# The order of the gathers and scatters on GpSimd's queue in a two-layer modulated FFN

## The chip, the cores and the metric

The kernel runs on one core of one Trainium2 chip. The metric is the device time of one execution in microseconds, the median of several runs. The profile is of one further execution.

## The reference

The input `x` has 64 samples of 32 channels by 512 positions. Two layers each add a branch to `x`. The conditioning network, the routing and the weight mixing are computed once; what repeats for each sample is this (cut):

```python
# layer 0: a mix of channels per sample, then a linear map with a routed low-rank term
y = jnp.einsum('boi,bih->boh', agg_w, x) + agg_b[:, :, None]
base = jnp.einsum('bsi,oi->bso', y, W_org)
h = jnp.einsum('bsi,eir->bser', y, lora_down)
x = x + base + jnp.einsum('be,bser,ero->bso', coeffs, h, lora_up)
# layer 1: a grouped convolution, then a per-head FFN on permuted columns
z = lax.conv_general_dilated(x, weight, (1,), [(4, 4)], feature_group_count=4) + ctx + bias
t = z.reshape(b * l, 512)[:, perm].reshape(b * l, 16, 32)
t = gelu(einsum('bhd,hdm->bhm', t, up)); t = einsum('bhm,hmd->bhd', t, down)
x = x + t.reshape(b * l, 512)[:, argsort(perm)].reshape(b, l, 512)
```

The permutation `perm` of the 512 positions is known only at run time. The kernel reads the permuted rows with an indirect DMA (a gather) and adds the result back with an indirect DMA that accumulates (a scatter).

## The kernel before

The 64 samples are worked through in `NCH` = 8 chunks of 8 samples (256 tokens, two groups `g` of 128). All matmuls, copies and DMAs are written out by hand for each engine, in its own block; semaphores join them. Names to know, for a chunk `j`:

- TensorE (the block `tensor`) runs a software pipeline over chunks. While it does layer 0 of chunk `i`, it does the convolution of chunk `i-1` (`conv`, L694), the heads' first matmuls of chunks `i-2` and `i-1` (`up_fill`, L729) and the heads' second matmuls of chunk `i-2` (`down_fill`, L744).
- VectorE adds the bias to the convolution and writes `z` (L540). SyncE stores `z` to a table in DRAM, `ztab[j % 2]` (`store_z`, L216), and counts the landing in `s_zt[g]`. It also stores the transposed residual `x1T` to the output (L219, counted in `s_xo[g]`), loads the next `x`, and reshapes `x1` into `x1p` with four DMAs a group (`phases`, L205), which the convolution waits for.
- GpSimd issues, for each chunk, four gathers (`gather`, L301, tiles `t` = 0 to 3, from `ztab` into `gat`) and four scatters (`scatter`, L310, from `oT` into the output). A gather waits for the stored `z` of both groups and for TensorE to have read the earlier `gat` tile (`s_up`). A scatter waits for the copy that wrote its `oT` tile (`s_oe`).
- A chunk's `oT` has two halves `f` (tiles 0 and 1, tiles 2 and 3). ScalarE writes each half from PSUM (`out_tiles`, L413) and waits before it for the scatters of the chunk before (`s_so`). In the last chunk VectorE writes it a tile at a time (`last_tile`, L589), with the same wait.
- After a chunk's scatters GpSimd waits until they have landed, and steps the row numbers `isc` by one (L341).

On GpSimd's queue the work of chunk `j` stands as: the two scatters of the first half of chunk `j-1`, the four gathers of chunk `j`, the two scatters of the second half of chunk `j-1`, and the step. The loop does chunks 1 to 6. Behind it stands the tail: two scatters of chunk 6, the four gathers of chunk 7, two scatters of chunk 6, the four scatters of chunk 7.

Of the kernel before, what the change touches and what calls it, by code (L numbers as in the profile page):

```python
# [24 lines left out]
NG = 2  # L25
NCH = B // (BG * NG)
# [6 lines left out]
HT = H * DH // P  # L33
HPT = P // DH
TPF = BANK // TN
NF = HT // TPF
# [19 lines left out]
def adaln_ffn(nc, x, pack_a, pack_b, wK, Wt, down, up, upf, idx, out):  # L56
# [3 lines left out]
    with ctx:  # L60
        def sb(name, shape, dt=F32):
            return ctx.enter_context(nc.sbuf_tensor(name, shape, dt))

        def sem(name):
            return ctx.enter_context(nc.semaphore(name))
# [40 lines left out]
        index = sb("index", [P, H + H // HPB + HT], I32)  # L106
        ig = index[:, H + H // HPB:]
        isc = sb("isc", [P, HT], I32)
        isc_last = sb("isc_last", [P, HT], I32)
# [62 lines left out]
        s_xo = [sem(f"x1T_out{g}") for g in range(NG)]  # L172
# [4 lines left out]
        s_ix = sem("index_stepped")  # L177

        def before(eng, s, value):

            if not isinstance(value, int) or value > 0:
                eng.wait_ge(s, value)
# [100 lines left out]
        @block.gpsimd  # L283
        def _(pool):
            limit = pool.alloc_register("limit")
            freed = [pool.alloc_register(f"freed{f}") for f in range(NF)]
            SET = 2

            def value(v, register=limit):


                if isinstance(v, int):
                    return v
                pool.reg_mov(register, v)
                return register

            def gather(t, odd, free):
                pool.wait_ge(s_ix, SET)

                before(pool, s_up, free)  # L300
                pool.indirect_dma_start(  # L301
                    out=gat[:, t, :], out_offset=None, in_=ztab[odd],
                    in_offset=bass.IndirectOffsetOnAxis(ap=ig[:, t:t + 1], axis=0),
                ).then_inc(s_g[t], 16)

            def scatter(j, t, index=isc):
                ready = value(NF * (NCH - 1) + t + 1 if j is NCH - 1 else NF * j + t // TPF + 1)
                pool.wait_ge(s_ix, SET)
                pool.wait_ge(s_oe, ready)
                pool.indirect_dma_start(  # L310
                    out=out.rearrange("l (c t) -> (l c) t", t=TN),
                    out_offset=bass.IndirectOffsetOnAxis(ap=index[:, t:t + 1], axis=0),
                    in_=oT[:, t, :], in_offset=None, compute_op=ALU.add,
                ).then_inc(s_so[t], 16)

            def scatters(j, f):
                if f == 0:
                    pool.wait_ge(s_ix, SET)
                    for g in range(NG):
                        pool.wait_ge(s_xo[g], 16 * (j + 1))  # L320
                for t in range(TPF * f, TPF * f + TPF):
                    scatter(j, t)

            def chunk(j, odd):
                more = not isinstance(j, int) or j > 0
                if more:
                    scatters(j - 1, 0)
                free = [value(NF * (j - 1) + f + 1, freed[f]) for f in range(NF)]
                stored = value(16 * (j + 1))
                pool.wait_ge(s_ix, SET)  # L330
                for g in range(NG):
                    pool.wait_ge(s_zt[g], stored)
                for t in range(HT):
                    gather(t, odd, free[t // TPF])
                if more:
                    scatters(j - 1, 1)
                    done = value(16 * j)
                    pool.wait_ge(s_ix, SET)
                    for t in range(HT):
                        pool.wait_ge(s_so[t], done)  # L340
                    pool.tensor_scalar(isc[:, :], isc[:, :], 1.0, None, ALU.add).then_inc(s_ix, 1)  # L341
                    pool.wait_ge(s_ix, j + SET)

            pool.memset(mixer[:, :, :], 0.0).then_inc(s_mz, 1)
            pool.memset(x1p[:, :, :], 0.0).then_inc(s_pz, 1)
            pool.wait_ge(s_idx, 16)
            pool.wait_ge(s_mz, 1)
            pool.wait_ge(s_pz, 1)

            pool.tensor_scalar(isc_last[:, :], ig, float(NCH), float(NCH - 1), ALU.mult, ALU.add).then_inc(s_ix, 1)  # L350
            pool.wait_ge(s_ix, 1)
            pool.tensor_scalar(isc[:, :], ig, float(NCH), None, ALU.mult).then_inc(s_ix, 1)
            pool.wait_ge(s_ix, 2)
            chunk(0, 0)
            with pool.Fori(1, NCH - 1, 2) as j:
                chunk(j, 1)
                chunk(j + 1, 0)
            scatters(NCH - 2, 0)
            for g in range(NG):
                pool.wait_ge(s_zt[g], 16 * NCH)  # L360
            for t in range(HT):
                gather(t, 1, NF * (NCH - 2) + t // TPF + 1)
            scatters(NCH - 2, 1)
            for g in range(NG):
                pool.wait_ge(s_xo[g], 16 * NCH)
            for t in range(HT):
                scatter(NCH - 1, t, isc_last)


        @block.scalar  # L370
# [578 lines left out]
```

## Time and profile before

| what | us |
|---|---|
| runs | 293.26, 294.65, 295.09 (median 294.65) |
| the profiled execution, its device time | 294.79 |
| its span, first to last instruction | 292.9 |
| TensorE matmul busy | 263.4 (90%) |
| GpSimd busy | 87.2 (30%) |
| the 32 gathers on GpSimd | 31.4 |
| the 28 scatters of chunks 0 to 6 on GpSimd | 44.5 |

The span begins with a setup of some 45 us, then the chunks follow each other about every 30.4 us, and from about 257 us the pipeline runs empty. A DMA_INDIRECT row on POOL (GpSimd) is the time in which GpSimd prepares that DMA; the data moves afterwards, and "to landing" counts from the start of that row until the semaphore moves. SPq rows are SyncE issuing a DMA. The number in brackets at a row's end is the idle time of that engine ahead of the row, and what ended it; "issue" is idle time for which the profile shows no releaser.

### The profile page before, as it was taken

The page shows a single profiled execution, that of the slowest core. Times are in us where ns is not written, and L with a number is a line of the kernel's source. Part 1 is how long each engine was busy: PE and PEld are TensorE (multiplying, and loading weights), DVE is VectorE, ACT ScalarE, POOL GpSimd, SP SyncE. Part 2 cuts the span into 40 slices and gives each one's busy share as a digit, 9 for nine tenths or more (in the row PEclk, how much of TensorE's full clock was granted, in tenths as well). Part 3 has the DMA queues.
Part 4 walks back from the last instruction along what each step waited for, and adds up shares of the span by engine and source line. Part 5 has one row for each costly group of instructions (what it writes and reads, how often), then busy time and mean ns, then how long its engine had stood idle before and what let it go on. Part 6 is the DMA issues. An engine that isn't in the chain of part 4 may idle for free.

```text
span 292.9 us, 5293 instructions
## 1 busy us (share of the span) xinstructions
PE 263.4 (90%) x1989; PEld 212.4 (73%) x1989; DVE 94.5 (32%) x179; ACT 105.0 (36%) x187; POOL 87.2 (30%) x78
## 2 busy tenths in 40 slices
PE   2919999999999999999999999999999999897540
PEld 1408888988887888887898789779977897684110
DVE  1435348326322532243233522252216221010010
ACT  5511212311552176117611662157314741232330
POOL 4000000032015600670057004720463035404782
PEclk9995899999999999999999999999999999999875
DMA  6539541543147614741564345444364325535363
GB/s 212 208 124 225 151 195 36 131 141 92 34 112 161 117 30 125 154 100 35 142 116 111 61 107 106 145 72 107 87 156 79 78 47 140 97 82 114 90 72 38
DMA packets 39070, 32.43 MB, mean 111 GB/s; under 512 B 5514, under 2 KB 35082, under 8 KB 38546
## 3 DMA queue, kind: packets, MB, share of 16 engines
q1 hardware_dynamic: 32914, 23.88, 29.3%
q0 software_dynamic: 6144, 8.39, 17.7%
q8 instruction: 8, 0.13, 0.2%
q14 instruction: 4, 0.03, 0.0%
HBM read 15.20 MB, written 12.86 MB: 96 GB/s over the span
## 4 chain that ended last, share of the span: by engine, by line
PE 85%; DMA 6%; issue 2%; POOL 1%; DVE 1%; ACT 1%; POOLq 1%; SPq 0%; ACTq 0%; DVEq 0%
PE ps_a L694 15%; PE ps_b L707 11%; PE ps_b L709 10%; PE ps_b L708 10%; PE ps_up L729 6%; PE ps_a L707 6%; PE ps_a L662 6%; PE ps_a L708 5%; PE ps_a L709 5%; PE ps_dn L744 4%; DMA kern_tab<-kern 3%; PE ps_b L702 2%; POOL out_t L310 1%; DMA gat<-ztab,index 1%; DMA ztab<-z 1%
## 5 line engine op out<-in xcount | busy, mean ns | idle before, releaser
L310 POOL DMA_INDIRECT out_t<-oT,isc x28 | 44.5, 1589 | 101.3 <-ACT oT L413 94.9
L301 POOL DMA_INDIRECT gat<-ztab,index x32 | 31.4, 981 | 79.0 <-issue 77.8
L694 PEld LDWEIGHTS ps_a<-pb,x1p 128*128 128x128 f32 x384 | 44.6, 192 | 3.4 <-issue 2.8
L694 PE MATMUL ps_a<-pb,x1p 128*128 128x128 f32 x384 | 46.3, 277 | 0.0
L707 PE MATMUL ps_a<-y_h,dw_h 128*128 128x256 f32 x128 | 37.4, 292 | 0.0
L709 PE MATMUL ps_a<-y_h,dw_l 128*128 128x256 f32 x128 | 35.9, 280 | 0.0
L708 PE MATMUL ps_a<-y_l,dw_h 128*128 128x256 f32 x128 | 35.9, 280 | 0.0
L407 ACT ACTIVATE act<-ps_up 128x512 f32<-128x512 f32 x56 | 28.9, 604 | 13.4 <-PE ps_up L729 13.4
L384 ACT CAST y_h<-yf 128x512 fp32r<-128x512 f32 x16 | 9.9, 620 | 61.1 <-DVE yf L500 47.2
L707 PE MATMUL ps_b<-Wt_h,y_h 128*128 128x512 f32 x60 | 25.7, 429 | 1.2 <-DVE x L562 0.8
L562 DVE TENSOR_TENSOR x<-ps_b,xr 128x512 f32<-128x512 f32 x15 | 10.4, 692 | 47.9 <-PE ps_b L709 47.9
L707 PEld LDWEIGHTS ps_a<-y_h,dw_h 128*128 128x128 f32 x128 | 24.1, 189 | 2.1 <-issue 2.0
L548 DVE TENSOR_TENSOR hf<-ps_a,coefT 128x512 f32<-128x512 f32 x16 | 11.1, 692 | 43.6 <-PE ps_a L709 43.5
L707 PE MATMUL ps_b<-up_h,h_h 128*128 128x512 f32 x60 | 24.9, 414 | 0.0
L709 PE MATMUL ps_b<-Wt_h,y_l 128*128 128x512 f32 x60 | 24.3, 405 | 0.0
L708 PEld LDWEIGHTS ps_a<-y_l,dw_h 128*128 128x128 f32 x128 | 24.1, 189 | 0.0
L708 PE MATMUL ps_b<-Wt_l,y_h 128*128 128x512 f32 x60 | 24.1, 402 | 0.0
L709 PEld LDWEIGHTS ps_a<-y_h,dw_l 128*128 128x128 f32 x128 | 24.1, 188 | 0.0
L709 PE MATMUL ps_b<-up_h,h_l 128*128 128x512 f32 x60 | 23.5, 392 | 0.0
L708 PE MATMUL ps_b<-up_l,h_h 128*128 128x512 f32 x60 | 23.5, 391 | 0.0
L662 PE MATMUL ps_a<-mixer,xs 128*128 (+1 forms) x128 | 17.4, 295 | 6.5 <-DMA mixer<-kern_tab 6.5
L662 PEld LDWEIGHTS ps_a<-mixer,xs 128*128 128x128 f32 x128 | 17.1, 209 | 7.9 <-DMA mixer<-kern_tab 7.3
(112 smaller groups left out, 351.7 us busy)
## 6 DMA issues: line engine op xcount, KB each, us to landing
xs<-in_x SPq DMA_DIRECT2D x16, 256.0 KB, 3.7
x1p<-x SPq DMA_DIRECT2D x64, 64.0 KB, 2.2
ztab<-z SPq DMA_DIRECT2D x16, 256.0 KB, 2.6
out_t<-x1T SPq DMA_DIRECT2D x16, 256.0 KB, 3.1
stage_w<-in_down SPq DMA_DIRECT2D x1, 1024.0 KB, 7.0
stage_w<-in_Wt SPq DMA_DIRECT2D x1, 1024.0 KB, 8.9
stage_w<-in_up SPq DMA_DIRECT2D x1, 1024.0 KB, 7.9
conv_bias<-ctx_b_tab SPq DMA_DIRECT2D x1, 1024.0 KB, 4.8
```

Source lines behind the costliest of these rows:

```text
L301: pool.indirect_dma_start(out=gat[:, t, :], out_offset=None, in_=ztab[odd], in_offset=bass.IndirectOffsetOnAxis(ap=ig[:, t:t + 1], axis=0) ...
L310: pool.indirect_dma_start(out=out.rearrange("l (c t) -> (l c) t", t=TN), out_offset=bass.IndirectOffsetOnAxis(ap=index[:, t:t + 1], axis=0 ...
L407: sc.activation(act[:, f, q, :], ps_up[q][:, :], ACT.Gelu).then_inc(s_ga, 1)
L548: ve.tensor_tensor(hf[:, n, :, :].rearrange("p t (b o) -> p t b o", b=CB), bank[:, :].rearrange("p (t b o) -> p t b o", t=TPB, b=CB), by, ...
L562: ve.tensor_tensor(x1[:, g, :], bank[:, :], xr[:, g, :], ALU.add).then_inc(s_x1, 1)
L662: last = mm(ps_a[g][:, P * r:P * r + P], xs[:, g, P * r:P * r + P], mixer[:, i * NG + g, :], start=True, stop=True)
L694: last = mm(bank[:, P * b:P * b + P], x1p[:, BG * g + b, k:k + M], Bp("W3")[:, P * k:P * k + P], start=k == 0, stop=k == TAPB - 1)
L707: mm(dst, lh, rh, start=start, stop=False)
L708: mm(dst, lh, rl, start=False, stop=False)
L709: return mm(dst, ll, rh, start=False, stop=stop)
L729: last = mm(banks[q][:, at:at + TN], upf_s[rows, t, :], gat[rows, t, :], start=True, stop=True)
L744: last = mm(bank[DH * q:DH * q + DH, at:at + TN], Bp("dn")[:, DH * h:DH * h + DH], act[:, t // TPF, q, TN * (t % TPF):TN * (t % TPF) + TN] ...
```

## The change

GpSimd issues the four gathers of chunk `j` first and then all four scatters of chunk `j-1` in a row, in the chunks 1 to 6 and in the tail. The limits that the scatters wait for are put in registers once ahead of the four. Waits, tiles and data stay the same, and so do the other engines' instructions.

```diff
-            def scatter(j, t, index=isc):
-                ready = value(NF * (NCH - 1) + t + 1 if j is NCH - 1 else NF * j + t // TPF + 1)
+            def scatter(j, t, ready, index=isc):
                 pool.wait_ge(s_ix, SET)
                 pool.wait_ge(s_oe, ready)
...
-            def scatters(j, f):
-                if f == 0:
-                    pool.wait_ge(s_ix, SET)
-                    for g in range(NG):
-                        pool.wait_ge(s_xo[g], 16 * (j + 1))
-                for t in range(TPF * f, TPF * f + TPF):
-                    scatter(j, t)
+            def scatters(j):
+                copied = [value(NF * j + f + 1, freed[f]) for f in range(NF)]
+                base = value(16 * (j + 1))
+                pool.wait_ge(s_ix, SET)
+                for g in range(NG):
+                    pool.wait_ge(s_xo[g], base)
+                for t in range(HT):
+                    scatter(j, t, copied[t // TPF])
 
             def chunk(j, odd):
                 more = not isinstance(j, int) or j > 0
-                if more:
-                    scatters(j - 1, 0)
                 free = [value(NF * (j - 1) + f + 1, freed[f]) for f in range(NF)]
...
                 for t in range(HT):
                     gather(t, odd, free[t // TPF])
                 if more:
-                    scatters(j - 1, 1)
+                    scatters(j - 1)
                     done = value(16 * j)
...
-            scatters(NCH - 2, 0)
             for g in range(NG):
                 pool.wait_ge(s_zt[g], 16 * NCH)
             for t in range(HT):
                 gather(t, 1, NF * (NCH - 2) + t // TPF + 1)
-            scatters(NCH - 2, 1)
+            scatters(NCH - 2)
             for g in range(NG):
                 pool.wait_ge(s_xo[g], 16 * NCH)
             for t in range(HT):
-                scatter(NCH - 1, t, isc_last)
+                scatter(NCH - 1, t, NF * (NCH - 1) + t + 1, isc_last)
```

On GpSimd's queue the loop's body holds two chunks, an odd and an even one; this is the first of them before. `z_table` is the semaphore `s_zt`, `oT_copied` is `s_oe`, `heads_up` is `s_up`, `x1T_out` is `s_xo`, `scattered` is `s_so`.

```order
L320 REGISTER_ALU [waits index_stepped]
L294 ISA [waits x1T_out1,x1T_out0]
L310 DMA out_t<-oT,isc 4096x256 [waits oT_copied,index_stepped] x2
L294 ISA
L301 DMA gat<-ztab,index 128x256 [waits index_stepped,z_table1,heads_up,z_table0]
L301 DMA gat<-ztab,index 128x256 [waits heads_up,index_stepped] x3
L310 DMA out_t<-oT,isc 4096x256 [waits oT_copied,index_stepped] x2
L341 TENSOR_SCALAR isc<-isc 128x4 [waits scattered2,scattered1,scattered3,scattered0,index_stepped]
```

The same chunk of the loop on GpSimd's queue in the changed kernel:

```order
L294 ISA
L301 DMA gat<-ztab,index 128x256 [waits index_stepped,z_table1,heads_up,z_table0]
L301 DMA gat<-ztab,index 128x256 [waits heads_up,index_stepped] x3
L294 ISA
L309 DMA out_t<-oT,isc 4096x256 [waits index_stepped,x1T_out1,oT_copied,x1T_out0]
L309 DMA out_t<-oT,isc 4096x256 [waits oT_copied,index_stepped] x3
L339 TENSOR_SCALAR isc<-isc 128x4 [waits scattered2,scattered1,scattered3,scattered0,index_stepped]
```

Two scatters have moved from ahead of the four gathers to behind them. The wait for the stored `z` now stands at the head of the chunk, and every scatter of the chunk stands behind it.

GpSimd's tail before, behind the loop:

```order
L310 DMA out_t<-oT,isc 4096x256 [waits index_stepped,x1T_out1,oT_copied,x1T_out0]
L310 DMA out_t<-oT,isc 4096x256 [waits oT_copied,index_stepped]
L301 DMA gat<-ztab,index 128x256 [waits index_stepped,heads_up,z_table1,z_table0]
L301 DMA gat<-ztab,index 128x256 [waits heads_up,index_stepped] x3
L310 DMA out_t<-oT,isc 4096x256 [waits oT_copied,index_stepped] x2
L310 DMA out_t<-oT,isc_last 4096x256 [waits index_stepped,oT_copied,x1T_out1,x1T_out0]
L310 DMA out_t<-oT,isc_last 4096x256 [waits oT_copied,index_stepped] x3
```

GpSimd's tail in the changed kernel:

```order
L301 DMA gat<-ztab,index 128x256 [waits index_stepped,heads_up,z_table1,z_table0]
L301 DMA gat<-ztab,index 128x256 [waits heads_up,index_stepped] x3
L309 DMA out_t<-oT,isc 4096x256 [waits index_stepped,x1T_out1,oT_copied,x1T_out0]
L309 DMA out_t<-oT,isc 4096x256 [waits oT_copied,index_stepped] x3
L309 DMA out_t<-oT,isc_last 4096x256 [waits index_stepped,oT_copied,x1T_out1,x1T_out0]
L309 DMA out_t<-oT,isc_last 4096x256 [waits oT_copied,index_stepped] x3
```

The tail holds the same four gathers and eight scatters. Its first instruction waited for the copy of `oT`, and now waits for the stored `z`.

## Rows read from the trace of the kernel before

**Rows 1.** Page, part 1: engine, busy us, share, instructions
```profile
PE 263.4 (90%) x1989; PEld 212.4 (73%) x1989; DVE 94.5 (32%) x179; ACT 105.0 (36%) x187; POOL 87.2 (30%) x78
```

**Rows 2.** Waits of PE, 110 to 260 us: us in total, times, longest
```profile
PE ps_b L707 <- DVE x L562: 0.8, 1, 0.8
```

**Rows 3.** Timeline of POOL, chunk 2, a scatter of chunk 6: start us, us, what
```profile
116.73 1.58 POOL L310 DMA_INDIRECT out_t<-oT,isc  x1 [12.54 <-ACT oT L413]
...
122.42 1.04 POOL L301 DMA_INDIRECT gat<-ztab,index  x1 [2.23 <-issue]
...
127.54 1.63 POOL L310 DMA_INDIRECT out_t<-oT,isc  x1 [0.30 <-issue]
129.47 1.57 POOL L310 DMA_INDIRECT out_t<-oT,isc  x1 [0.30 <-issue]
133.73 0.40 POOL L341 TENSOR_SCALAR isc<-isc 128x4 int32<-128x4 int32 x1 [2.69 <-DMA out_t<-oT,isc]
...
249.45 1.63 POOL L310 DMA_INDIRECT out_t<-oT,isc  x1 [0.30 <-issue]
```

**Rows 4.** Timeline of SP: three of the stores of z, second group
```profile
88.44 0.51 SPq L216 DMA_DIRECT2D ztab<-z  x1
...
118.84 0.54 SPq L216 DMA_DIRECT2D ztab<-z  x1
...
265.51 0.51 SPq L216 DMA_DIRECT2D ztab<-z  x1
```

**Rows 5.** Timeline of POOL: the first gather behind the store at 88.44
```profile
92.25 1.02 POOL L301 DMA_INDIRECT gat<-ztab,index  x1 [2.32 <-issue]
```

**Rows 6.** Timeline of POOL, the tail
```profile
267.56 1.59 POOL L310 DMA_INDIRECT out_t<-oT,isc  x1 [11.41 <-ACT oT L413]
...
271.32 1.04 POOL L301 DMA_INDIRECT gat<-ztab,index  x1 [0.30 <-issue]
...
276.44 1.62 POOL L310 DMA_INDIRECT out_t<-oT,isc  x1 [0.30 <-issue]
278.36 1.56 POOL L310 DMA_INDIRECT out_t<-oT,isc  x1 [0.30 <-issue]
280.23 1.56 POOL L310 DMA_INDIRECT out_t<-oT,isc_last  x1 [0.30 <-DVE oT L589]
282.09 1.55 POOL L310 DMA_INDIRECT out_t<-oT,isc_last  x1 [0.30 <-issue]
...
285.80 1.55 POOL L310 DMA_INDIRECT out_t<-oT,isc_last  x1 [0.30 <-issue]
```

**Rows 7.** Timeline of ACT and DVE: writers of oT, one in the loop, the last
```profile
115.39 0.58 ACT L413 COPY oT<-ps_dn 128x512 f32<-128x512 f32 x1
...
282.48 0.42 DVE L589 COPY oT<-ps_up 128x256 f32<-128x256 f32 x1 [0.99 <-PE ps_up L744]
```

**Rows 8.** DMA to landing of the scatters: tile oT, whole span
```profile
DMA to landing us min/median/max: 3.6/3.9/5.4
```

**Rows 9.** Timeline of SP: x1p loads, a first group, the last second group
```profile
98.62 2.55 SPq L205 DMA_DIRECT2D x1p<-x  x4
...
258.37 2.48 SPq L205 DMA_DIRECT2D x1p<-x  x4
```

**Rows 10.** Tile x1p, windows 97 to 105 and 257 to 263
```profile
DMA to landing us min/median/max: 2.9/3.4/3.8
...
DMA to landing us min/median/max: 2.1/2.1/2.2
```

**Rows 11.** Timeline of PE: convolutions behind those loads
```profile
106.51 2.84 PE L694 MATMUL ps_a<-pb,x1p 128*128 128x128 f32 x24
...
261.74 2.94 PE L694 MATMUL ps_a<-pb,x1p 128*128 128x128 f32 x24
```

**Rows 12.** Windows: stretch, us, busy by engine, granted clock, DMA share, GB/s
```profile
89.00:92.00 3.00, 3.00 (x22) 2.78 (x21) 0.69 (x1) 0.40 (x1) 0.93 (x1) 1.00 0.98 212
...
284.00:286.00 2.00, 0.00 (x0) 0.00 (x0) 0.00 (x0) 0.00 (x0) 1.70 (x2) 0.50 0.71 66
```

## The prediction

> **What bounds the kernel now.** I read the page's busy times first, then the waits of TensorE, then GpSimd's timeline in the loop and in the tail. The page says TensorE: its matmuls are busy for 263.4 us, 90% of the span, GpSimd for 87.2 us, 30% [rows 1]. A busy matmul row doesn't prove a full engine, so the waits decide. Between 110 and 260 us, about five chunks, TensorE waited once for another engine, 0.8 us for VectorE's `x1`, and never for a gather or a DMA [rows 2]. So in the loop nothing on GpSimd sets the time.
>
> GpSimd's timeline in a chunk shows the old order: it stands idle until `oT` is copied, issues two scatters at 116.73, is idle again for 2.23 us, issues the gathers from 122.42 and the other two scatters from 127.54 [rows 3]. The 2.23 us is a wait for the stored `z`: SyncE issued that store at 118.84 [rows 4], 3.58 us ahead of the first gather. In chunk 1 the store at 88.44 and the gather at 92.25 are 3.81 us apart [rows 4, 5]. These are the extremes of the seven chunks in which GpSimd was free when `z` came, and their middle is 3.70 us.
>
> The tail is another stage. From 267.56 to the end of the last scatter at 285.80 + 1.55 = 287.35 GpSimd does twelve indirect DMAs with 0.30 us between any two [rows 6]. The reader is to see that the 0.30 is the same whether the row names "issue" or VectorE's copy as the releaser: GpSimd waits for nobody there. Its last scatter is also the last work in the span. So the tail's length is GpSimd's own 19.79 us, and its end is set by when that block may start.
>
> **The change in the loop.** Two scatters (1.58 us each with 0.30 behind, some 3.8 us together) go from ahead of the gathers to behind them. The gathers don't start earlier, since they waited for `z` and not for GpSimd. They don't start later either. The scatters and the step behind them end one pair later: the step at 133.73 goes to about 133.7 + 3.7 = 137.4 [rows 3]. Who waits for them? The same GpSimd, whose next duty is the next chunk's first gather, some 30.4 us behind 122.42, thus at 152.8: 15 us of cover. And ScalarE's copy into `oT`, which stands at 115.39 and so at 145.8 in the next chunk [rows 7]. The scatters of the first half would start at 127.54 and 129.47 and land 3.9 us later, 5.4 at the most [rows 8], by 134.9: 10.9 us of cover. Without that cover each microsecond would go to ScalarE and from there to TensorE's `down_fill`. With it the loop's edit costs nothing on these engines.
>
> The moved DMAs also count on the DMA engines. The first pair leaves a stretch in which the DMA share is 0.98 [rows 12], and comes into the stretch where `x1p` is loaded. Beside two scatters those loads take up to 3.8 us, alone 2.1 [rows 10]. The first group's loads are issued from 98.62 over 2.55 us [rows 9], so the last lands by about 100.6 + 3.8 = 104.4; the convolution that needs them starts at 106.51 [rows 11]. Cover 2.1 us at the least, so nothing. One place is tighter: the last chunk's second group, loaded from 258.37 for a convolution at 261.74, 3.37 us later [rows 9, 11]. Four scatters from 249.45 [rows 3] would start their fourth at 249.45 + 1.92 + 1.87 + 1.86 = 255.1 and land it near 259.0, so they still touch the first of these loads. Between 2.1 and 3.8 us for it, the cost lies between 0 and 3.8 - 3.37 = 0.43 us. I take 0, since most of the loads come after the scatters.
>
> **The change in the tail.** The block's first instruction was a scatter, free to go at 267.56 when `oT` was copied. Now it is the gather, which needs the `z` stored from 265.51. With 3.70 us (3.58 to 3.81) the gather starts at 269.21 (269.09 to 269.32), 1.65 us after the old start and 2.11 us ahead of the old gather at 271.32. Then, from [rows 6]:
> - four gathers: 276.44 - 271.32 = 5.12 us;
> - seven scatter steps: 1.92 (276.44 to 278.36), 1.87 (to 280.23) and five of 1.86, together 13.09 us;
> - the last scatter: 1.55 us.
>
> That is 19.76 us, the same work as before to 0.03. The end is 269.21 + 19.76 = 288.97 instead of 287.35: 1.62 us later. The two scatters used to fill the time in which `z` was on its way, and that fill is gone. The earlier gathers feed the heads 2.11 us sooner, which buys nothing, because their results queue behind all four scatters of chunk 6.
>
> The wait that is new on the path: the copy into tile `t` of `oT` needs scatter `t` of chunk 6 landed, and that scatter is now always four steps ahead of the one that sends the new contents, 1.92 + 1.87 + 1.86 + 1.86 = 7.51 us. Needed are 3.9 us to land [rows 8], 0.42 for the copy and 0.76 from a copy's end to its scatter (115.97 to 116.73) [rows 3, 7], together 5.1, or 6.6 with the longest landing. It holds. What follows the last scatter (5.55 us in the span, its landing above all) stays, with -0.3 to +1.5 us by the least and the longest landing.
>
> Sum against the profiled execution: 294.79 + 1.62 = 296.4 us. That execution is 0.14 above the median of the runs, so the forecast in terms of that median is 296.3 us.
>
> **A rule weighed against the rows.** The scatters' rows of 1.55 to 1.63 us with 0.30 between them say that preparing such a DMA fills GpSimd's queue [rows 6]. The Trainium skill, "DMA: Bandwidth & Descriptors", section "Anatomy of one DMA — SWDGE (gpsimd) path", calls the generation of descriptors small and puts most of a DMA's fixed cost into the confirmation of its last write. By that rule eight scatters in a row would hardly hold each other up, and the result would be the second rival's 292.7; the trace doesn't agree, at 1.86 us a step.
>
> **Rivals.**
> 1. *No change, 294.7.* The scatters leave the stretch of the `z` store, `z` lands sooner and the tail starts as early as before. For: the share of 0.98 there [rows 12]. Against: at that share 3.81 us passed from store to gather, beside another pair of scatters 3.58. To win back 1.62 us, 3.70 would have to become 2.08.
> 2. *Faster, 292.7.* GpSimd's rows are rough spans and not the bound; the heads' chain (gather, matmuls, gelu, copy, last scatter) sets the end, which moves with the gathers: 294.79 - 2.11 = 292.7. For: the profile names VectorE's copy as releaser of the scatter at 280.23 [rows 6]. Against: that gap is 0.30 like the others. VectorE's last copy ends at 282.90 [rows 7], by then at 280.79; with 0.76 its scatter could start at 281.55, while the queue reaches it at 269.21 + 5.12 + 13.09 = 287.42. The chain would decide only if a scatter step took (281.55 - 274.33) / 7 = 1.03 us or less, not 1.86.
> 3. *Slower, 298 or more.* Eight scatters in a row pile up on the DMA engines, their landing exceeds 7.51 - 0.42 - 0.76 = 6.3 us, and the last chunk's copies wait; each microsecond above is one at the end. For: landings of 5.4 us occur [rows 8]. Against: the tail's scatters keep the DMA engines 0.71 busy [rows 12], less than they could take. A landing of 8 us would give 296.4 + 1.7 = 298.1.
>
> **How the numbers follow.** The forecast gets 0.78, no change 0.10, faster 0.05, slower 0.07. A difference under 1%, 2.9 us, can't be told from no change in this kernel, whose runs lie between 293.26 and 295.09. The forecast is 0.55% slower and so within 1%, as are the first rival and most of the second (0.7% faster). Faster by over 1% keeps 0.02. Slower by over 1%, above 297.6, gets 0.08: most of the third rival, and the forecast with a long last landing (+1.5). The likeliest case alone runs from +1.2 (a short landing, an early gather) to +2.2 us (with the 0.43), 295.9 to 296.9; with the runs' scatter and the first rival the range is 294.5 to 297.8.
>
> **What would show it.** Right: TensorE waits between 110 and 260 us as before; the tail's first gather about 3.7 us behind the last `z` store, near 269.2; the same 0.30 us between its twelve rows; the last scatter ending near 289.0. Wrong: a gap ahead of a scatter of chunk 7 (third rival), gathers less than 3 us behind the store (first), scatter steps well under 1.86 us (second), or a wait of TensorE for `x1p` in the loop.

## The result

The changed kernel takes 296.35 us, the median of 13 runs (294.45 to 297.38); the kernel before takes 294.88 us in 13 runs (292.49 to 295.34). The ratio is 1.0059, with a 95% interval of 1.0032 to 1.0086: 0.9 to 2.5 us slower, 1.7 in the middle. The forecast was 296.3 us. The profiled execution took 296.02 us with a span of 294.1, against 294.79 and 292.9 before: 1.23 us more.

TensorE's waits in the loop first, the same view as [rows 2], of the changed kernel from 110 to 260 us:

```profile
PE ps_b L704 <- DVE x L559: 0.8, 1, 0.8
```

It is the same single wait of 0.8 us. GpSimd's timeline in the loop, the rows that answer to [rows 3]:

```profile
122.23 1.09 POOL L301 DMA_INDIRECT gat<-ztab,index  x1 [15.56 <-DMA ztab<-z]
...
127.41 1.63 POOL L309 DMA_INDIRECT out_t<-oT,isc  x1 [0.30 <-issue]
...
133.09 1.55 POOL L309 DMA_INDIRECT out_t<-oT,isc  x1 [0.30 <-issue]
137.00 0.22 POOL L339 TENSOR_SCALAR isc<-isc 128x4 int32<-128x4 int32 x1 [2.35 <-DMA out_t<-oT,isc]
152.65 1.09 POOL L301 DMA_INDIRECT gat<-ztab,index  x1 [15.43 <-DMA ztab<-z]
```

The gathers start 0.2 us sooner, the step 3.3 us later, and 15.43 us of idle time still lie behind it. The reader is to see that the same 0.30 stands between the rows as before, only their order has changed.

The tail is where the time went. The last store of `z` on SyncE's queue, and then GpSimd's timeline, which answers to [rows 6]:

```profile
265.39 0.51 SPq L216 DMA_DIRECT2D ztab<-z  x1
```

```profile
268.75 1.08 POOL L301 DMA_INDIRECT gat<-ztab,index  x1 [9.83 <-DMA ztab<-z]
270.14 0.98 POOL L301 DMA_INDIRECT gat<-ztab,index  x1 [0.31 <-issue]
...
273.93 1.63 POOL L309 DMA_INDIRECT out_t<-oT,isc  x1 [0.30 <-issue]
275.86 1.56 POOL L309 DMA_INDIRECT out_t<-oT,isc  x1 [0.30 <-issue]
...
281.45 1.55 POOL L309 DMA_INDIRECT out_t<-oT,isc_last  x1 [0.30 <-issue]
...
287.03 1.55 POOL L309 DMA_INDIRECT out_t<-oT,isc_last  x1 [0.31 <-issue]
```

The block starts at 268.75 instead of 267.56, and its first row is now released by the store of `z`, no longer by ScalarE's copy of `oT`. It runs with 0.30 or 0.31 us between any two rows for 19.83 us and ends at 288.58 instead of 287.35. The chain of waits, in its last part, tells the same (start, us, what):

```profile
265.39 2.57 DMA ztab<-z
...
268.75 0.37 POOL gat L301
...
273.93 1.63 POOL out_t L309
...
287.03 1.55 POOL out_t L309
```

It goes from the store of `z` straight into GpSimd's queue and stays there. VectorE's copies, which stood in this chain before, have left it. Their first two rows in VectorE's timeline, before and then in the changed kernel:

```profile
277.35 0.42 DVE L589 COPY oT<-ps_dn 128x256 f32<-128x256 f32 x1 [11.87 <-PE ps_dn L744]
279.62 0.42 DVE L589 COPY oT<-ps_up 128x256 f32<-128x256 f32 x1 [1.85 <-PE ps_up L744]
```

```profile
278.00 0.42 DVE L586 COPY oT<-ps_dn 128x256 f32<-128x256 f32 x1 [12.63 <-DMA out_t<-oT,isc]
279.77 0.42 DVE L586 COPY oT<-ps_up 128x256 f32<-128x256 f32 x1 [1.35 <-DMA out_t<-oT,isc]
```

The new wait is there: a copy now waits for the landing of a scatter of chunk 6. But the copy ends at 278.42 and its scatter comes to the head of the queue at 281.45, so the wait costs nothing. The rows before also show that the copy had no real place in the old chain: the scatter at 280.23 [rows 6] needs the first copy, done at 277.77, and the profile named the second, done at 280.04.

### The profile page after: what moved, and what is told of

Read it like the earlier page. It is cut to its first block, busy times and chain, and to the rows that moved or that the text cites. A ratio compares the mean times of both kernels' runs of the same rounds, so it can differ in the third digit from the quotient of the medians.

```text
span 294.1 us, 5269 instructions
## 1 busy us (share of the span) xinstructions
PE 261.5 (89%) x1989; PEld 211.0 (72%) x1989; DVE 94.4 (32%) x179; ACT 105.0 (36%) x187; POOL 86.7 (29%) x78
## 4 chain that ended last, share of the span: by engine, by line
PE 82%; DMA 6%; issue 4%; POOL 3%; DVE 1%; ACT 1%; POOLq 1%; SPq 1%; ACTq 0%; DVEq 0%
PE ps_a L691 15%; PE ps_b L704 11%; PE ps_b L706 10%; PE ps_b L705 10%; PE ps_a L704 6%; PE ps_a L706 5%; PE ps_a L705 5%; PE ps_up L726 5%; PE ps_a L659 4%; PE ps_dn L741 4%; DMA kern_tab<-kern 3%; POOL out_t L309 3%; PE ps_b L699 2%; DMA mix_bias<-kern_b_tab 2%; DMA ztab<-z 1%
```

## The experiments

The runs of one kernel spread over as much as 3 us. In the twelve profiles the differences outside the tail arise in the setup: the first gather of chunk 0 starts at 61.18 us at the earliest (e7) and at 64.40 at the latest (e8), and from there to the start of chunk 7's first `z` store pass 198.44 to 198.49 us in every one, whichever order the loop has. So each profile is also read on a scale of its own, from the start of that store (261.18 us before, 261.06 after) to the end of the last scatter. I call it the tail.

| kernel | tail, us | against before | ratio of the times (95%) |
|---|---|---|---|
| before | 26.17 | | |
| changed | 27.52 | +1.35 | 1.0059 (1.0032 to 1.0086) |
| e1, loop alone | 26.24 | +0.07 | 1.0000 (0.9976 to 1.0025) |
| e2, tail alone | 27.51 | +1.34 | 1.0046 (1.0020 to 1.0071) |
| e4, one scatter first | 26.16 | -0.01 | 0.9985 (0.9961 to 1.0010) |
| e7, two scatters left out | 23.78 | -2.39 | 0.9905 (0.9869 to 0.9942) |
| e3, four scatters first | 29.60 | +3.43 | 1.0127 (1.0083 to 1.0171) |
| e5, before with early `oT` | 25.14 | -1.03 | 0.9962 (0.9938 to 0.9986) |
| e6, changed with early `oT` | 28.48 | +2.31 | 1.0072 (1.0047 to 1.0096) |
| e8, three first, early `oT` | 25.05 | -1.12 | 0.9960 (0.9941 to 0.9980) |
| e9, as e8, more fillers | 23.53 | -2.64 | 0.9895 (0.9860 to 0.9931) |
| e10, as e5, more fillers | 25.33 | -0.84 | 0.9975 (0.9951 to 0.9999) |

**The two halves of the change.** e1 takes the changed kernel and gives it the old tail:

```diff
...
+            for t in range(2):
+                scatter(NCH - 2, t, NF * (NCH - 2) + t // TPF + 1)
             for g in range(NG):
                 pool.wait_ge(s_zt[g], 16 * NCH)
             for t in range(HT):
                 gather(t, 1, NF * (NCH - 2) + t // TPF + 1)
-            scatters(NCH - 2)
+            for t in range(2, HT):
+                scatter(NCH - 2, t, NF * (NCH - 2) + t // TPF + 1)
```

> The loop in the new order, the tail in the old one (two scatters, four gathers, six scatters). Theory (the tail alone costs): same time as the kernel before, within 0.5 us; the tail's first scatter near 267.5 and its last scatter ending near 287.3, as before. Rival (the loop's moved scatters cost, through x1p or the landing of chunk 5's scatters): 1 to 1.7 us slower than before, with the tail starting that much later.

Its time is that of the kernel before, ratio 1.0000 with some 0.7 us to either side, and its tail 0.07 us from it. Its loop, from chunk 0's first gather to chunk 7's first `z` store, takes 198.46 us (63.31 to 261.77) against 198.45 (62.73 to 261.18). The loop's part costs nothing that can be measured.

e2 takes the kernel before and gives it the new tail alone:

```diff
-            scatters(NCH - 2, 0)
             for g in range(NG):
                 pool.wait_ge(s_zt[g], 16 * NCH)
             for t in range(HT):
                 gather(t, 1, NF * (NCH - 2) + t // TPF + 1)
+            scatters(NCH - 2, 0)
             scatters(NCH - 2, 1)
```

> The loop in the old order, the tail in the new one. Theory: 1.2 to 1.7 us slower than before, first gather of the tail 3.4 to 3.7 us behind the last z store, twelve rows with 0.30 us between. Rival (the loop costs): same as before within 0.5 us.

The tail is 1.34 us longer, as in the changed kernel, and the first gather starts 3.37 us behind its `z` store, by SyncE's and GpSimd's timelines of e2:

```profile
265.80 0.51 SPq L216 DMA_DIRECT2D ztab<-z  x1
...
269.17 1.07 POOL L301 DMA_INDIRECT gat<-ztab,index  x1 [13.40 <-DMA ztab<-z]
```

The whole loss is in the tail.

**The wait for `z`, or the row of scatters.** e4 is e1 with 1 in place of 2: one scatter ahead of the gathers, three behind.

> The changed kernel, but in the tail one scatter of chunk 6 stands ahead of the gathers and three behind. Theory (the cost is the time in which GpSimd waits for z, not the row of scatters): the one scatter starts near 267.5 and ends when z has come, so the block starts as early as before and the time is that of the kernel before, within 0.5 us. Rival (seven scatters in a row hold each other up, or chunk 7's copies wait for their landing): at least half of the change's 1.5 us stays, 0.8 us slower than before or more, and a gap over 0.4 us stands ahead of a scatter of chunk 7.

GpSimd's timeline of e4, head of the tail:

```profile
267.73 1.57 POOL L309 DMA_INDIRECT out_t<-oT,isc  x1 [8.59 <-ACT oT L416]
269.61 1.03 POOL L301 DMA_INDIRECT gat<-ztab,index  x1 [0.30 <-issue]
```

One scatter fills the wait for `z` to within the usual 0.30 us, and the loss is gone: tail -0.01 us, ratio 0.9985. Seven scatters in a row behind the gathers do no harm.

**What one scatter costs.** e7 leaves two scatters of chunk 6 out of the changed kernel:

```diff
-            scatters(NCH - 2)
...
+            for t in range(TPF, HT):
+                scatter(NCH - 2, t, NF * (NCH - 2) + 2)
...
-                ve.wait_ge(s_so[t], 16 * (NCH - 1))
+                ve.wait_ge(s_so[t], 16 * (NCH - 2 + t // TPF))
```

> The changed kernel without the first two scatters of chunk 6 in the tail: the heads' branch of that chunk isn't added for tiles 0 and 1, and the copies of chunk 7 for these tiles don't wait for it. Theory (GpSimd's own steps set the end): two steps less, 1.86 to 1.92 us each, so 3.7 to 3.8 us faster than the changed kernel and about 2.2 us faster than before; ten rows with 0.30 us between. Rival (preparing a scatter is cheap and the heads' chain or the landing sets the end): the time stays within 1 us of the changed kernel's and a gap opens ahead of the scatters of chunk 7.

The tail is 3.74 us shorter than the changed kernel's, two steps of 1.87, and its ten rows have 0.30 us between them. The median of its six runs is 291.56 us, the ratio 0.9905, which is 1.7 to 3.9 us below the kernel before; the tail is the sharper number. So a scatter's place in the queue is paid in full at the end, and preparing it isn't cheap here.

**The other order.** e3 puts all four scatters of chunk 6 ahead of the gathers in the kernel before (both `scatters` calls stand ahead of the wait for `z`).

> The kernel before, but in the tail all four scatters of chunk 6 stand ahead of the gathers. Theory (the end is the later of GpSimd's queue and the heads' chain): the queue's 19.8 us still start near 267.5, but the gathers start about 3.7 us later than before, near 275.1, so the chain through the last copy (some 286.6 plus 0.76 to its scatter) passes the queue: gaps of about 2 us in all ahead of the scatters of chunk 7, and 1.6 to 2.1 us slower than before. Rival (GpSimd's queue alone, whatever the order): same as before within 0.5 us. Rival (the gathers' start alone sets the end): 3.7 us slower than before.

It is 1.27% slower (0.83% to 1.71%, four runs), tail +3.43 us, which is more than I had expected. GpSimd's timeline of e3, its first gather and from the last gather on, VectorE's first copy, and below them the windows (columns as in [rows 12]):

```profile
273.56 1.04 POOL L301 DMA_INDIRECT gat<-ztab,index  x1 [0.31 <-issue]
...
277.43 0.95 POOL L301 DMA_INDIRECT gat<-ztab,index  x1 [0.30 <-issue]
282.10 1.61 POOL L310 DMA_INDIRECT out_t<-oT,isc_last  x1 [3.73 <-DVE oT L589]
284.04 1.57 POOL L310 DMA_INDIRECT out_t<-oT,isc_last  x1 [0.33 <-issue]
```

```profile
280.85 0.42 DVE L589 COPY oT<-ps_dn 128x256 f32<-128x256 f32 x1 [16.83 <-PE ps_dn L744]
```

```profile
276.00:278.00 2.00, 1.24 (x8) 0.52 (x8) 0.00 (x0) 0.27 (x1) 1.52 (x2) 0.50 0.33 90
278.00:280.00 2.00, 1.47 (x12) 0.75 (x16) 0.00 (x0) 1.11 (x5) 0.37 (x1) 0.50 0.35 107
280.00:282.00 2.00, 2.00 (x20) 0.64 (x16) 0.42 (x1) 1.03 (x4) 0.00 (x0) 0.50 0.00 0
```

There is the gap of 3.73 us: GpSimd waits for VectorE's copy, so the heads' chain has passed the queue, as the theory says. What I had sized wrongly is the chain's own speed. TensorE had nothing to do from about 270 us until the gathers landed, its granted clock was 0.50 (1.2 GHz) from 276 us on, and from the first gather to the first copy 7.29 us passed (273.56 to 280.85); before, it had been 6.03 (271.32 to 277.35). The gathers landed in 2.7 to 2.8 us in both, so the difference lies behind them: from the first head's matmul to the copy 4.43 us (from 276.42) against 3.20 (from 274.15). The rival by which the gathers' start alone sets the end would give this size too (3.7 us). But it fails in the changed kernel, where the first gather starts 2.57 us earlier (268.75 against 271.32) and the end comes 1.23 us later; and in e4, where it starts 1.71 us earlier (269.61) and the time is the same.

**An earlier start of the queue.** e5 changes TensorE's and ScalarE's order in the kernel before, so that the first half of `oT` is ready sooner:

```diff
             conv(NCH - 1, 0, last_chunk=True)
+            down_fill(NCH - 2, 0)
             up_fill(NCH - 2, 1)
             conv(NCH - 1, 1, last_chunk=True)
-            for f in range(NF):
-                down_fill(NCH - 2, f)
+            down_fill(NCH - 2, 1)
...
-            gelu(NCH - 2, 1)
             out_tiles(NCH - 2, 0)
+            gelu(NCH - 2, 1)
```

> The kernel before, but TensorE does chunk 6's first down_fill ahead of the last up_fill and convolution, and ScalarE's copy of oT moves with it. The first half of oT is ready some 4 us sooner, the last z about 1.0 us later. Theory: two scatters start near 263.3, GpSimd then waits for z, gathers from about 270.0 (3.4 to 3.7 us behind a store near 266.5), six scatters behind; 5.12 + 10.9 us from there, end near 286.1, 1.2 us faster than before. Rival (the heads' chain or z sets the end): z is 1.0 us later, so 0 to 1 us slower than before.

The tail is 1.03 us shorter, the ratio 0.9962. GpSimd's timeline of e5:

```profile
263.66 1.59 POOL L310 DMA_INDIRECT out_t<-oT,isc  x1 [7.39 <-ACT oT L413]
265.55 1.57 POOL L310 DMA_INDIRECT out_t<-oT,isc  x1 [0.30 <-issue]
270.79 1.03 POOL L301 DMA_INDIRECT gat<-ztab,index  x1 [3.67 <-issue]
```

Two scatters are done before `z` is there, and the end is earlier although `z` comes 1.0 us later (5.33 us between the two `z` stores instead of 4.33).

e6 makes the same move in the changed kernel.

> The changed kernel with the same move on TensorE and ScalarE. Theory: the tail's block starts with the gathers, so z alone matters, and it comes about 1.0 us later: 1 us slower than the changed kernel, some 2.5 us slower than before, with no idle time between the twelve rows. Rival (the copy of oT holds the block in both orders): faster than the changed kernel.

The second `z` store and the first gather of e6, from SyncE's and GpSimd's timelines:

```profile
266.88 0.51 SPq L216 DMA_DIRECT2D ztab<-z  x1
...
270.24 1.08 POOL L301 DMA_INDIRECT gat<-ztab,index  x1 [10.90 <-DMA ztab<-z]
```

The tail is 0.96 us longer than the changed kernel's: the 1.00 us by which `z` comes later, to 0.04. One edit on TensorE, and with opposite signs in the two orders. That is what a queue whose start is set by `z` in the one and by `oT` in the other must show.

**A version that beats both.** e8 is e6 with three scatters ahead of the gathers.

> The changed kernel with that move and three scatters of chunk 6 ahead of the gathers, one behind. Theory: the gap in which GpSimd waits for z is filled with three scatters; the third, bound by the second copy of oT, starts near 268.8, the gathers near 270.7, five scatters behind: end near 284.8, 2.0 to 2.8 us faster than before, and about 4 us faster than the changed kernel. Rival (the heads' chain sets the end by then): within 0.7 us of the kernel with two scatters ahead (e5).

It gains 1.12 us on the tail, no more than e5: the rival was right. GpSimd's timeline of e8, behind the gathers, shows where the rest stayed:

```profile
277.27 1.63 POOL L309 DMA_INDIRECT out_t<-oT,isc  x1 [0.30 <-issue]
280.20 1.58 POOL L309 DMA_INDIRECT out_t<-oT,isc_last  x1 [1.30 <-DVE oT L592]
282.31 1.56 POOL L309 DMA_INDIRECT out_t<-oT,isc_last  x1 [0.54 <-issue]
284.50 1.56 POOL L309 DMA_INDIRECT out_t<-oT,isc_last  x1 [0.62 <-issue]
```

With the gathers this late and the queue behind them this short, the heads' chain is the later one. e9 keeps TensorE busy longer ahead of the last gathers:

```diff
-WARM, WARM_LAST = 4, 3
+WARM, WARM_LAST = 4, 5
```

> The kernel with three scatters of chunk 6 ahead of the gathers and the moved down_fill (e8), with five instead of three filler matmuls in which TensorE waits for the last gathers. In e8 a gap of 1.30 us stood ahead of the first scatter of chunk 7, and TensorE's granted clock was 0.50 to 0.60 from 276 to 282 us. Theory (in e8 the heads' chain at the lower clock was the later one, so the move's gain was lost there): with the clock at 1.00 the chain's first copy comes about 0.7 us sooner, the gaps of 1.30, 0.54 and 0.62 shrink to 0.30 to 0.6, and the time falls 0.8 to 1.5 us below e8's, 2 to 2.7 us below the kernel before. Rival (the gap comes from the wait for landed scatters): no change from e8 within 0.5 us.

It takes 291.53 us, ratio 0.9895 (0.9860 to 0.9931), 2.0 to 4.1 us faster than before, and its tail is 2.64 us shorter. The same part of its GpSimd timeline, and a window of the matmuls of chunk 7:

```profile
275.80 1.63 POOL L309 DMA_INDIRECT out_t<-oT,isc  x1 [0.30 <-issue]
277.74 1.58 POOL L309 DMA_INDIRECT out_t<-oT,isc_last  x1 [0.30 <-issue]
279.62 1.56 POOL L309 DMA_INDIRECT out_t<-oT,isc_last  x1 [0.30 <-issue]
```

```profile
276.00:278.00 2.00, 1.68 (x24) 0.50 (x16) 0.42 (x1) 1.64 (x6) 1.70 (x2) 1.00 0.27 74
```

At the granted clock of 1.00 (2.4 GHz) the gaps are back to 0.30 us, and the queue sets the end again.

e10 was to be the control, e5 with the same fillers.

> The kernel with two scatters ahead of the gathers and the moved down_fill (e5), also with five filler matmuls. There GpSimd had 0.30 us between all its rows behind the gathers. Theory (GpSimd's queue sets that end, not the chain): TensorE's matmuls of the last chunk run faster, the time stays that of e5 within 0.5 us. Rival (the clock sets the tail in any case): 0.8 us or more faster than e5.

Its time is that of e5 (ratios 0.9975 and 0.9962), but it decides less than I wanted. The windows of e10:

```profile
276.00:278.00 2.00, 1.50 (x12) 0.75 (x16) 0.00 (x0) 1.11 (x5) 1.70 (x2) 0.63 0.43 117
278.00:280.00 2.00, 2.00 (x20) 0.67 (x16) 0.42 (x1) 1.02 (x5) 1.69 (x2) 0.51 0.40 50
```

The clock fell here in spite of the fillers, so the chain wasn't faster (6.76 us from the first gather to the first copy, 6.72 in e5), and whether a faster chain would have helped e5 was not tried by it. That there is no gap in e5's rows speaks against it.

## Why the prediction was right

- **The loop costs nothing.** Right. TensorE's only wait in it is the same, e1 shows it alone, and the covers came out as worked out: the step at 137.00 (forecast 137.4), the next gather at 152.65 (152.8). The scatters landed in 3.7 to 4.3 us, where the longest had been 5.4 [rows 8].
- **The tight place, chunk 7's loads of `x1p`.** The cost was taken as 0 between 0 and 0.43 us. The loads landed in 2.1 to 2.2 us, as before [rows 10]; the 0 was right.
- **GpSimd's block keeps its length.** 19.76 us were worked out, 19.83 measured, and twelve rows with 0.30 or 0.31 us between them. e7 prices a step at 1.87 us.
- **The block starts at `z` plus 3.70 us.** The mechanism was right and this term 0.34 us too large: 268.75 - 265.39 = 3.36 us. In the rows from which the 3.70 came, two scatters had just been issued when `z` was stored, and it is these that lengthen it: where none stands ahead of the wait, the distance is shorter, in the loop of the changed kernel 3.50 (118.73 to 122.23), in the tails of e2 and e6 3.37 and 3.36. The cleanest pair is e5 and e6, with the same order on TensorE: 3.79 us with two scatters ahead, 3.36 with none, and the store of `z` itself landed 3.0 us after its issue in the one and 2.6 in the other. So the end moved by 1.23 us in the profile and not by 1.62: 0.34 less for this term, 0.12 less because this execution's `z` was stored that much sooner, 0.07 more for the block's length. The medians are 1.47 us apart. That the forecast of 296.3 meets the measured 296.35 so closely is in part luck: the shift was forecast 0.15 us larger than that, and the kernel before came out 0.23 us above the median from which the forecast was counted.
- **The new wait for the landed scatters.** Foreseen at 5.1 us of 7.51. Scatter 0 of chunk 6 went at 273.93, the copy ended at 278.42, 4.49 us later, and 3.03 us were left.
- **The rivals.** No change: the first gather comes 3.36 us behind the store, where this rival needed 2.08, and e2 and e6 show that the end moves with it. Its mechanism did act, though: without scatters ahead `z` lands sooner, and the 0.34 us above is its size. Faster, with the heads' chain as the bound: it fails in the changed kernel, but the chain is the bound in e3 and e8, where the queue gets shorter or the gathers later. Slower, with scatters piling up: the eight of the tail landed in 3.7 to 4.0 us, where this rival needed over 6.3, and e4 refutes it too.
- **The rule weighed.** By the Trainium skill, "DMA: Bandwidth & Descriptors", section "Anatomy of one DMA — SWDGE (gpsimd) path", generation is the small part of such a DMA. Here it is the part that counts: 1.87 us a scatter in e7, one behind the other, while the landings of 3.7 us and more overlap.

## What to carry to other kernels

Putting the producers of the next stage first is of no use when the queue that issues them is itself the bound: what counts then is when its first instruction may start, and that no gap opens behind. Work that is already free to go belongs into the time in which the queue would wait for its next input, and one such DMA of the right length can be enough. Before shortening a queue at the end, look at how far the next chain lies behind it. Here that was 1.3 us at its closest (before, the second copy of chunk 7 ended at 280.04, with 0.76 more to its scatter, which the queue reached at 282.09), and the gain in e9 needed both shortened.

## What the runs showed of the hardware

- The distance from issuing the store of `z` to the first gather was 3.36 to 3.53 us with an idle GpSimd (in chunk 0, its first gather, some 3.6) and 3.54 to 3.98 with two or three scatters just ahead (3.98 in e10, from 268.08 to 272.06, where the store took 3.2 us to land). I had not set the two apart.
- TensorE's clock in the tail is a part of the heads' chain: from first gather to first copy 5.78 us at 1.00 (e9), 6.81 and 7.29 where 0.50 was granted on the way (e8, e3). In the changed kernel TensorE waited only 0.20 us for the gathers and kept 1.00 to 280 us; before, it waited 2.56 us, and the clock was 0.65 and then 0.50 from 276 to 280. So the heads ran faster in the slower kernel, which is one more sign that the queue set its end. In e9 and e10 TensorE paused for 0.9 us between the fillers and the first head's matmuls; the clock held in the one and fell in the other. Why was not settled.
- The differences between the profiles, outside the tail, come from the setup. The clock granted between 22 and 45 us was 0.91 in e7 and 0.74 in e8, and their first gathers lie 3.2 us apart. That the clock is the reason is not shown.
